# A three-layer graph network on 100,000 nodes: who normalises the edge rows, where attention stands, and how the edge indices are read

### Which function is being tuned?

```python
s = jnp.sum(Kh[src] * Qh[dst] * Eh, axis=-1, keepdims=True) / np.sqrt(DH)
score = jnp.exp(jnp.clip(s, -5.0, 5.0))
msg = Vh[src] * score
wV = jax.ops.segment_sum(msg, dst, num_segments=n)
Z = jax.ops.segment_sum(score, dst, num_segments=n)
h_attn = (wV / (Z + 1e-06)).reshape(n, D)
h1 = layer_norm(h + (h_attn @ wo + bo), g1, be1)
ffn = jax.nn.relu(h1 @ w1 + b1) @ w2 + b2
return layer_norm(h1 + ffn, g2, be2)
```

### Which lines change?

GpSimd no longer takes part in `norm_x`; VectorE does it for all units of the RAW edge phases, between the carry's scan and `whole_sums`. The attention of a unit stands directly behind its whole sums, no longer in the next period. The indices are loaded as rows of 1,000 per unit on 25 partitions, converted, turned by 26 transposes on TensorE, and copied into place; the previous and next targets come from the same rows, which two extra columns widen. The memset of `carryT` moves from GpSimd to VectorE, and the gather indices are made before the flags.

```diff
-            sp.dma_start(columns(dst_i[0:EP, :]), by_unit(dst)).then_inc(e_loaded, 16)
-            sp.dma_start(columns(src_i[0:EP, :]), by_unit(src)).then_inc(e_loaded, 16)
+            grid = dst.rearrange("(u e) -> u e", e=EP * GP)
+            sp.dma_start(dst_i[:, 1:EP * GP + 1], grid).then_inc(e_loaded, 16)
+            sp.dma_start(src_i[:, :], src.rearrange("(u e) -> u e", e=EP * GP)).then_inc(e_loaded, 16)
+            sp.dma_start(dst_i[1:EUNITS, 0:1], grid[0:EUNITS - 1, EP * GP - 1:EP * GP]).then_inc(e_loaded, 16)
+            sp.dma_start(dst_i[0:EUNITS - 1, EP * GP + 1:EP * GP + 2], grid[1:EUNITS, 0:1]).then_inc(e_loaded, 16)
...
-            pool.memset(carryT[:, :], 0.0)
...
-            def norm_x(ph, u):
-                g, h = 2 * GP, u.slot
-                hold(*x_rstd_ready.done(ph, u))
-                hold(*ends_in_psum.before(ph, u))
-                pool.tensor_tensor(out=N0[:, h, :, :], in0=XM[:, h, :, :],
-                                   in1=st0[:, h, 3, :].unsqueeze(2).to_broadcast([128, g, D]), op=ALU.mult
-                                   ).then_inc(x_normed.sem, 1)
             def edges(ph):
                 def body(at):
-                    if ph in RAW:
-                        for u in at(2):
-                            if u.n >= FIRST:
-                                norm_x(ph, u)
                     for u in at(-3):
                         scatter(ph, u)
...
-            act.dma_start(prev_i[1:EP, :], grid[0:EP - 1, :, GP - 1]).then_inc(e_loaded, 16)
-            act.dma_start(next_i[0:EP - 1, :], grid[1:EP, :, 0]).then_inc(e_loaded, 16)
-            act.dma_start(prev_i[0:1, 1:EUNITS], grid[EP - 1:EP, 0:EUNITS - 1, GP - 1]).then_inc(e_loaded, 16)
-            act.dma_start(next_i[EP - 1:EP, 0:EUNITS - 1], grid[0:1, 1:EUNITS, 0]).then_inc(e_loaded, 16)
...
+            dve.wait_ge(e_loaded, 64)
+            dve.tensor_copy(dst_w[:, 0:EP * GP + 2], dst_i)
+            dve.tensor_copy(src_w[:, 0:EP * GP], src_i)
+            dve.drain().then_inc(idx_float, 1)
+            dve.wait_ge(idx_turned, 1)
+            dve.tensor_copy(by_column(dst_f), turned(1))
+            dve.tensor_copy(by_column(shift_f), turned(0))
+            dve.tensor_copy(by_column(far_f), turned(2))
+            for s in range(2):
+                dve.tensor_copy(gidx[0:EP, :, s:GP:2].rearrange("p u j -> p j u"), turned(10)[:, 1 - s:GP:2, :])
...
+            pe.wait_ge(idx_float, 1)
+            for k in range(GP + 2):
+                pe.transpose(banks[0:EP, 7, EUNITS * k:EUNITS * (k + 1)], dst_w[:, k:k + GP * (EP - 1) + 1:GP],
+                             ident[0:EUNITS, 0:EUNITS])
...
                         for u in at(-3):
                             squares2(ph, u)
-                    for u in at(-1):
-                        attention(ph, u)
                     for u in at(-2):
                         norm1(ph, u)
...
                     for u in at(0):
                         carry_of(u)
-                        whole_sums(ph, u)
                     if ph in RAW:
                         for u in at(2):
-                            if u.n < FIRST:
-                                norm_x(ph, u)
+                            norm_x(ph, u)
+                    for u in at(0):
+                        whole_sums(ph, u)
+                        attention(ph, u)
```

More of the change, by code:

```diff
@@ L35 @@
 EPS, ZEPS = 1e-5, 1e-6
-FIRST = 3
 LN_EXP_SET = 6
@@ L165, in build @@
         eps_col = col("eps")
[L168 to L171, removed]
+        edges_i = sb("edges_i", [64, EP * GP + 2], i32)
+        dst_i, src_i = edges_i[0:EUNITS, :], edges_i[32:32 + EUNITS, 0:EP * GP]
         dst_f = sb("dst_f", [128, ET])
@@ L222, in build @@
         GB = sb("GB", [128, GSLOTS, 2 * GP, D])
+        dst_w, src_w = (OUT[0:EUNITS, h, :, :].rearrange("p g d -> p (g d)") for h in range(2))
         banks = pb("banks", [128, 8, 512])
@@ L322, in build @@
         w_loaded, m_loaded, ones_set, prep = sem("w_loaded"), sem("m_loaded"), sem("ones_set"), sem("prep")
-        pool_set, passed = sem("pool_set"), sem("passed")
+        pool_set = sem("pool_set")
         w_turned, w_taken = sem("w_turned"), sem("w_taken")
         e_loaded, idx_ready = sem("e_loaded"), sem("idx_ready")
+        idx_float, idx_turned = sem("idx_float"), sem("idx_turned")
         runs_ready, runs_stored, runs_loaded = sem("runs_ready"), sem("runs_stored"), sem("runs_loaded")
@@ L408, in _ @@
         def _(sp):
[L410 to L414, removed]
             for k in range(2):
@@ L610, in run @@
                         put(ph[1], u)
-                        if nxt in RAW and i + 2 < FIRST + 2:
+                        if nxt in RAW and i < 3:
                             load_x(nxt, Unit(i + 2))
@@ L644, in _ @@
             pool.dma_start(W2S[:, :, :], W2.rearrange("l a b -> a l b")).then_inc(m_loaded, 16)
-            pool.memset(carryT[:, :], 0.0)
             pool.wait_ge(idx_ready, 1)
             pool.drain().then_inc(prep, 1)
-            def hold(sem_, value):
-                pool.wait_ge(sem_, value)
-                pool.sem_inc(passed, 1)
             def gather(l):
@@ L717, in _ @@
                 act.sem_inc(c.sem, AHEAD)
-            grid = dst.rearrange("(u p g) -> p u g", p=EP, g=GP)
-            act.wait_ge(ones_set, 1)
-            act.dma_start(prev_i[1:EP, :], grid[0:EP - 1, :, GP - 1]).then_inc(e_loaded, 16)
-            act.dma_start(next_i[0:EP - 1, :], grid[1:EP, :, 0]).then_inc(e_loaded, 16)
-            act.dma_start(prev_i[0:1, 1:EUNITS], grid[EP - 1:EP, 0:EUNITS - 1, GP - 1]).then_inc(e_loaded, 16)
-            act.dma_start(next_i[EP - 1:EP, 0:EUNITS - 1], grid[0:1, 1:EUNITS, 0]).then_inc(e_loaded, 16)
             act.wait_ge(ones_set, 2)
@@ L931, in chain @@
                 dve.wait_ge(ones_set, done[0])
[L934 to L937, removed]
+            for k in (0, EP * GP + 1):
+                dve.memset(dst_i[:, k:k + 1], -1)
             chain(dve.drain())
@@ L959, in by_unit, with by_column, turned @@
                 return t[:, :].rearrange("p (u g) -> p u g", g=GP)
-            dve.wait_ge(e_loaded, 96)
-            chain(dve.tensor_copy(dst_f[:, :], dst_i[:, :]))
-            dve.tensor_copy(shift_f[:, 1:ET], dst_f[:, 0:ET - 1])
+            def by_column(t):
+                return t[0:EP, :].rearrange("p (u g) -> p g u", g=GP)
+            def turned(k, n=GP):
+                return banks[0:EP, 7, EUNITS * k:EUNITS * (k + n)].rearrange("p (g u) -> p g u", u=EUNITS)
+            dve.memset(dst_f[:, :], float(FAR))
+            for t in (shift_f, far_f, carryT):
+                dve.memset(t[:, :], 0.0)
+            dve.memset(gidx[:, :, :], 0)
+            dve.wait_ge(e_loaded, 64)
[8 more added lines that the diff above has]
+                dve.tensor_copy(gidx[0:EP, :, s:GP:2].rearrange("p u j -> p j u"), turned(10)[:, 1 - s:GP:2, :])
             chain(dve.drain())
-            dve.tensor_copy(by_unit(shift_f)[:, :, 0], prev_i[:, :])
-            chain(dve.drain())
+            chain(dve.tensor_scalar(out=head[:, :], in0=dst_f[:, :], scalar1=float(N - 1), scalar2=None, op0=ALU.min))
+            dve.tensor_copy(gidx[:, :, GP:2 * GP], by_unit(head))
+            dve.drain().then_inc(idx_ready, 1)
+            dve.wait_ge(idx_ready, 1)
             chain(dve.tensor_tensor(out=cont[:, :], in0=dst_f[:, :], in1=shift_f[:, :], op=ALU.is_equal))
+            chain(dve.tensor_tensor(out=shift_f[:, :], in0=dst_f[:, :], in1=far_f[:, :], op=ALU.is_equal))
             dve.tensor_copy(by_unit(first)[:, :, 0], by_unit(cont)[:, :, 0])
@@ L971, in _ @@
             dve.memset(by_unit(inner)[:, :, 0:1], 0.0)
-            dve.tensor_copy(shift_f[:, 0:ET - 1], dst_f[:, 1:ET])
+            chain(dve.scalar_tensor_tensor(out=far_f[:, :], in0=shift_f[:, :], scalar=float(FAR), in1=dst_f[:, :],
+                                           op0=ALU.mult, op1=ALU.add))
+            dve.tensor_copy(sidx[:, :], far_f[:, :])
             chain(dve.drain())
-            dve.tensor_copy(by_unit(shift_f)[:, :, GP - 1], next_i[:, :])
             chain(dve.tensor_tensor_scan(out=head[:, :], data0=inner[:, :], data1=first[:, :], initial=0.0,
@@ L987, in _ @@
                 dve.tensor_scalar(out=heads[k][:, :], in0=heads[k][:, :], scalar1=float(D // n) ** -0.5, scalar2=None, op0=ALU.mult)
[L988 to L996, removed]
+            chain(dve.drain())
             dve.wait_ge(w_loaded, 16 * N_W)
@@ L1331, in _ @@
                 pe.sem_inc(c.sem, AHEAD)
+            pe.wait_ge(pool_set, 2)
+            pe.wait_ge(idx_float, 1)
+            for k in range(GP + 2):
+                pe.transpose(banks[0:EP, 7, EUNITS * k:EUNITS * (k + 1)], dst_w[:, k:k + GP * (EP - 1) + 1:GP],
+                             ident[0:EUNITS, 0:EUNITS])
+            for g in range(GP):
+                k = GP + 2 + g
+                ins = pe.transpose(banks[0:EP, 7, EUNITS * k:EUNITS * (k + 1)], src_w[:, g:g + GP * (EP - 1) + 1:GP],
```

(3 more changed lines are left out.)

### Where does the old version spend its time?

The page is one execution under the profiler, slowest core; times in us unless marked ns, Lnnn a source line. Parts: engine busy times, 40 slices in busy tenths (PEclk is TensorE's granted clock), DMA queues, the critical chain, the costliest instruction groups (busy, mean ns, idle before and its releaser), DMA issues.

```text
span 2899.3 us, 33802 instructions
## 1 busy us (share of the span) xinstructions
PE 2320.3 (80%) x10305; PEld 1044.2 (36%) x10305; DVE 2309.2 (80%) x3282; ACT 1972.3 (68%) x3798; POOL 1953.5 (67%) x1864
## 2 busy tenths in 40 slices
PE   1999999957888849999999698885677777367763
PEld 1333333324444413333333344442233333234441
DVE  4887888848999718888888478884899999588983
ACT  1998999955666628888888366663688888345552
POOL 5777777703777767777776046566777777768886
PEclk9999999988999969999999799997899999688776
DMA  5444444421222015556565232230677777322210
GB/s 62 129 145 145 147 142 148 133 96 60 69 70 67 28 62 174 188 193 197 188 199 187 93 98 90 89 93 29 184 233 233 231 236 228 109 92 72 72 61 30
DMA packets 190189, 369.76 MB, mean 128 GB/s; under 512 B 60334, under 2 KB 66742, under 8 KB 189942
## 3 DMA queue, kind: packets, MB, share of 16 engines
q1 hardware_dynamic: 123714, 310.65, 31.8%
q0 software_dynamic: 58016, 56.92, 9.2%
q10 hardware_dynamic: 8280, 0.03, 0.2%
HBM read 234.34 MB, written 135.80 MB: 128 GB/s over the span
## 4 chain that ended last, share of the span: by engine, by line
PE 49%; POOL 18%; DVE 14%; issue 11%; ACT 3%; DMA 3%; ACTq 1%; POOLq 1%; DVEq 0%; SPq 0%
POOL GB L661 13%; PE banks L1424 9%; PE banks L1416 8%; PE banks L1435 7%; PE banks L1431 6%; POOL out_dram L670 4%; PE banks L1443 4%; PE banks L1388 3%; PE banks L1378 3%; DVE S L1266 3%; PE banks L1405 2%; DVE NT L1098 2%; PE banks L1407 2%; PE banks L1356 1%; PE banks L1547 1%
## 5 line engine op out<-in xcount | busy, mean ns | idle before, releaser
L661 POOL DMA_INDIRECT GB<-in_x_dram,gidx x400 | 424.3, 1061 | 139.1 <-issue 139.1
L661 POOL DMA_INDIRECT GB<-normed,gidx x400 | 394.7, 987 | 130.9 <-issue 121.7
L661 POOL DMA_INDIRECT GB<-x,gidx x400 | 383.3, 958 | 130.8 <-issue 121.3
L1416 PE MATMUL banks<-SQ,mean 128*128 128x512 f32 x738 | 430.9, 667 | 5.0 <-ACT SQ L748 3.3
L753 ACT ACTIVATE LG<-banks,vec 128x512 f32<-128x512 f32 x369 | 251.9, 683 | 175.2 <-PE banks L1416 169.5
L670 POOL DMA_INDIRECT x<-OUT,sidx x200 | 208.6, 1043 | 234.5 <-DVE OUT L1141 168.8
L760 ACT ACTIVATE HID<-banks,vec 128x512 f32<-128x512 f32 x492 | 309.6, 681 | 52.6 <-PE banks L1424 45.8
L1098 DVE SCALAR_TENSOR_TENSOR NT<-banks,vec,R 128x512 f32<-128x512 f32 x369 | 274.5, 744 | 70.0 <-ACT R L755 69.8
L1424 PE MATMUL banks<-NT,w 64*128 64x512 f32 x984 | 282.3, 649 | 45.2 <-DVE N L1124 38.5
L748 ACT ACTIVATE SQ<-banks,vec 128x512 f32<-128x512 f32 x369 | 241.1, 685 | 72.3 <-PE banks L1407 39.6
L1443 PE MATMUL banks<-ident,ZT 128*128 128x128 f32 x1476 | 249.5, 294 | 42.6 <-ACT ZT L775 37.4
(11 more groups left out here) (150 smaller groups left out, 4704.1 us busy)
## 6 DMA issues: line engine op xcount, KB each, us to landing
X<-x SPq DMA_DIRECT2D x194, 256.0 KB
X<-in_x_dram SPq DMA_DIRECT2D x96, 512.0 KB
ends<-GB SPq DMA_DIRECT2D x75, 512.0 KB, 4.6
X<-ends SPq DMA_DIRECT2D x50, 512.0 KB
out_dram<-OUT SPq DMA_DIRECT2D x97, 256.0 KB
normed<-N SPq DMA_DIRECT2D x48, 512.0 KB
N<-normed SPq DMA_DIRECT2D x48, 512.0 KB
x<-OUT SPq DMA_DIRECT2D x48, 512.0 KB
```

The source lines that it names most:

```text
L661: pool.indirect_dma_start(out=GB[:, slot, g, :], out_offset=None, in_=table[l][:, :], in_offset=bass.IndirectOffsetOnAxis(ap=gidx[:, u, g: ...
L1416: pe.matmul(in_variance(ph, u), mean[:, :], SQ1[:, u.slot, :], start=True, stop=True).then_inc(variance_ready.sem, 1)
```

### How long did it take before?

| what | value |
| --- | --- |
| median of 3 runs | 2896.74 us (2891.95 to 2897.27) |
| the profiled execution's own time | 2901.14 us |
| its span in the trace | 2899.3 us |
| busy share TensorE, VectorE, ScalarE, GpSimd | 80%, 80%, 68%, 67% |
| chain that ended last, by engine | PE 49%, POOL 18%, DVE 14%, issue 11%, ACT 3%, DMA 3% |
| VectorE centring of 128x1024 (L1059), mean in edge phase 0 | 1224 ns |
| VectorE scan S (L1266) in edge phase 2, 128x520, mean | 2504 ns |
| GpSimd norm_x (L688) in edge phase 2, mean | 1897 ns |
| first row sum of dense phase 0 (L1049) starts at | 50.84 us |

### What was predicted before the run?

Transfers were taken to bound the start, VectorE edge phase 0, and GpSimd edge phase 2, where VectorE would bind afterwards. 2897 - 12 - 9 - 33 = 2843 us; the number given was 2846 us, between 2826 and 2870.

### Did it help?

The edit saved 0.58% of the run time.

The changed kernel takes 2882.01 us (median of 5 runs, 2876.81 to 2885.41) against 2897.27 us before (5 runs, 2891.95 to 2903.84): a ratio of 0.9942, 95% interval 0.9925 to 0.9958, so 15 us faster. The span of the profiled execution went from 2899.3 to 2881.6 us. That is less than a third of what was forecast, and the phases tell why. The scan S of sums marks them well, because each edge phase runs it 25 times. The rows of the scan's line in the program give, for each of the three edge phases in order, count, shortest/median/longest in ns, and start of the first and of the last.

A forecast was written before the change was run, and what follows sets the result against it.

The forecast's parts named there:

- the net for edge phase 0: Edge phase 0, VectorE: 1.22 - 0.37 - 1.28 = -0.43 us per unit over 22 units, 9 us saved.
- the risk for edge phase 0: Edge phase 0: scan stays slow from scatters and loads, costing 19 us; about 2904 us total; slower by over 0.2%: 0.03.
- The price of running beside GpSimd: Edge phase 0 scan: 2.577 us against 1.292; the extra 1.28 us comes from GpSimd's multiplication and returns without it.
- Edge phase 2: GpSimd's 13.71 us period gives way to VectorE's 12.2 us: 1.5 us per unit over 22 units, 33 us saved.
- The start: Before edge phase 0: with long rows, work that began at 42 us begins at about 30 us, 12 us saved.
- Edge phase 1: Edge phase 1 sees only a reordered attention, with near nothing gained.

### Why was the prediction wrong?

The direction was right, the size was not: 51 us were forecast, 15 came. The main cause of the small outcome is edge phase 0, which grew by 27.3 us (359.6 to 386.9 us between its first and last scan) and ate more than half of what the rest gained. With GpSimd's multiplication put back in that phase alone, the phase took 359.9 us and the kernel 2853.97 us.

**The step that failed** was the net for edge phase 0: VectorE pays 1.22 us for the multiplication, a wait absorbs 0.37, the scan gives back 1.28, so 0.43 us less per unit, 9 us saved. Each term was there: the multiplication measured 1.20 us, the wait ahead of the carry's spreading went, the scan fell from 2.58 to 1.29 us. What failed is that the scan's gain was taken as time of the chain, although the next operation was ready only 0.3 us before the old scan's end. Two costs stood in its place, each measured by taking it away:

- *A wait that the slow scan had hidden.* Next in VectorE's queue stood the sum of squares of a unit ahead. It needs ScalarE's square, which stands behind the copies of turned rows, which stand behind TensorE's scores and transposes. Before, the square was ready 0.3 us before the scan ended (852.26 against 852.52-852.60 us). Once the scan ended earlier, VectorE waited 0.98 us per unit, with the carry behind it in the queue. With the multiplication and the carry set ahead of the sum of squares, the wait was gone and the phase took 23.8 us less.
- *TensorE's clock.* Over 700 to 1000 us the granted clock fell from 1.00 to 0.94, and to 0.70 in one stretch of the net's first matmuls and the centring behind them, which stand on the chain of waits: 0.83 and 0.93 us each in the mean, not 0.64. With redundant transposes to keep TensorE busy the clock was 1.00 and the phase took 15.2 us less.

With both edits the phase took 347.0 us; -9 us on 359.6 would have been 350. The periods say the same. Before, one took 15.03 us, so the forecast meant 14.60 us. The changed kernel took 15.65 us where the clock stayed at 1.00 and 17.3 us where it did not; with the carry and the multiplication set ahead of the sum of squares 14.55 and 16.2 us; with the transposes as well 14.55 us throughout. So the wait cost 1.1 us in every period and the clock 1.65 us in each of 11, and these two account for the whole miss of that phase.

That a clock could fall was nowhere in the forecast. It named the risk for edge phase 0 as a scan that stays slow, at a cost of 19 us; the scan became fast and the phase still lost 27 us.

**The price of running beside GpSimd** was read rightly. The scan took 2.58 us, in the median, where GpSimd multiplied beside it and 1.29 us where GpSimd only scattered; one kernel with the multiplication on GpSimd in edge phase 0 and on VectorE in edge phase 2 showed both, 2.581 and 1.242 us. In the trace of before the multiplication ran from 849.56 to 851.46 us and the scan from 850.02 to 852.60 us: as if the scan had its 1.29 us only from 851.31 on. After, a scatter of 1.98 us that began 0.09 us behind the scan left it at 1.29 us. The Trainium skill, page "SBUF — State Buffer", section "Who interferes with whom", has this rule: a VectorE instruction with two inputs in SBUF contends with a GpSimd instruction that reads SBUF, and the order of issue decides which of the two is held. By that rule the scan (flags and payload, both in SBUF) waits for a multiplication that began ahead of it; the trace agrees with 2.58 against 1.29 us. It does not bear out the part on the order in one case: a scan that is recorded as starting 0.69 us ahead of the multiplication took 3.73 us in all.

```profile
2770.36 3.73 DVE L1266 TENSOR_TENSOR_SCAN S<-FL,PAY 128x520 f32<-128x520 f32 x1
...
2771.05 1.93 POOL L688 TENSOR_TENSOR N<-XM,st 128x1024 f32<-128x1024 f32 x1
```

All 43 scans that overlapped a multiplication before the change ended 1.09 to 1.15 us after its end, wherever they had begun.

**Edge phase 2**: 33 us were forecast, 24.7 came (341.8 to 317.1 us). The mechanism held: GpSimd had set the period of 13.71 us, and the chain left it. The size was off because VectorE alone was taken to bind at 12.2 us; the period became 12.63 us. The chain there runs from the scan over the carry's transpose and the next unit's queries on TensorE, which the forecast did not name. Its clock averaged 0.83 there (2660 to 2840 us), more than the 0.76 of before; whether a full clock would give the missing 0.4 us per period was not tested. With norm_x alone moved the phase took 318.1 us, so the rest of the change gives 1 us at most there.

**The start**: 12 us were forecast. The first row sum began 16.6 us earlier (50.84 to 34.20 us), and 13.8 us of it reached edge phase 0. The work that began at 42 us was expected to begin at 30 us; the first weight transpose began at 21.13 us, because it waits for the gather indices alone, which are made first. VectorE's index work ended at 25.5 us: the transposes, 18 and not the 26 named ahead of the result, ran from 14.09 to 18.43 us, and the copies out of PSUM began at 18.47 us. How much of the 16.6 us arrives is uncertain: in five kernels with the new loading, all with their first row sum at 34.2 us, the first scan began between 633.5 and 640.6 us, and at 651.2 and 654.4 us in two with the old one.

**Edge phase 1**: near nothing was forecast, and 6.1 us came (326.5 to 320.4 us). With attention ahead, VectorE reaches the sum of squares of the net's output later and no longer waits for it: 5.1 us over 16 units before, and no such wait after. In a kernel with attention in its old place the phase took 326.6 us.

In sum: forecast -12 - 9 - 33 = -54 (the number given, 2846 us, is 51 below the kernel before, and why it is not 54 is not said), measured -13.8 + 27.3 - 6.1 - 24.7 = -17.3 us by the traces.

What stays open is what lowers the clock. With GpSimd's multiplication back, TensorE waited 23.9 us over 17 units ahead of the net's first matmul, as long per unit as the 21.2 us over 16 of the changed kernel, and its clock was 1.00. With norm_x alone moved it waited 11.1 us over 16 units, as little as before the change, and its clock was 0.92. And with the other order on VectorE the clock fell, though TensorE waited less for other engines in all than before the change (2.0 against 2.4 us per unit). So neither this wait nor the sum of the waits decides it.

### What carries over to other kernels?

An operation that becomes faster gives its time back only as far as the next operation in its queue is ready: look up when that one's inputs come (here 0.3 us before the old end), and set work that is ready ahead of it. When work moves between engines, look also at the matmul engine's granted clock in the stretch where it stands on the chain; here it fell in 11 of 24 periods of a phase, with TensorE's work per period unchanged, and keeping it up was worth 15 us. And price a helper engine by what it does to its neighbours: GpSimd's 1.9 us multiplication cost VectorE 1.29 us of scan, more than VectorE's own 1.20 us for the work.

### What did the runs show of the hardware that was not expected?

- TensorE's granted clock fell from 1.00 to 0.94 over 700 to 1000 us although its work per unit was the same: 66 matmuls a period, 17.29 us long at 0.90 and 15.66 us at 1.00, within one phase of one kernel and with the same 1.33 us of idle time ahead of the net's first matmul. With 0.87 us of redundant transposes per unit it was 1.00 again, and the kernel took 2863.9 us, not 2882.0 us. The Trainium skill, page "TensorE: Matmul & The Clock Gate", section "What's actually happening", tells of a monitor of the engine's activity that lets it run at 2.4 GHz or at half of that; the trace agrees in that the granted clock of that stretch was lower and came back with more work.
- Work on TensorE that nobody needs can shorten a kernel: 136 more transposes in 17 units (204, not 68) came with a phase 15.2 us shorter.
